# Expert results added to the output rows by accumulating, scattering DMAs

**Profiler page.** One profiled execution on the slowest core, in us unless ns is written; L12 is line 12 of the kernel. 1 busy time (PEld: TensorE's weight loads), 2 busy tenths in 40 slices (PEclk: granted clock), 3 DMA queues, 4 the chain that ended last, 5 costly groups with the idle time before them and its releaser, 6 DMA issues.

```text
span 217.7 us, 3705 instructions
## 1 busy us (share of the span) xinstructions
PE 207.3 (95%) x1239; PEld 169.5 (78%) x1239; DVE 163.4 (75%) x407; ACT 126.6 (58%) x237; POOL 95.5 (44%) x86
## 2 busy tenths in 40 slices
PE   7899999999999988999999999999999999999891
PEld 3598887767677856789999997787788777877770
DVE  0746779998886867689897978986968698855382
ACT  2135355655636333624977724988999799897200
POOL 0330471739646678546052000147254645586200
PEclk9999999999999999999999999999999999999999
DMA  5999999500004370000006305997989996822104
GB/s 155 302 416 413 407 421 418 239 2 0 2 3 154 137 281 8 3 0 0 2 3 236 152 0 187 356 307 262 331 300 309 351 308 232 260 73 59 36 18 151
DMA packets 10195, 39.70 MB, mean 182 GB/s; under 512 B 1152, under 2 KB 4288, under 8 KB 7872
## 3 DMA queue, kind: packets, MB, share of 16 engines
q1 hardware_dynamic: 10176, 39.46, 51.1%
HBM read 37.06 MB, written 0.82 MB: 174 GB/s over the span
## 4 chain that ended last, share of the span: by engine, by line
PE 75%; DVE 10%; ACT 4%; issue 4%; DMA 3%; POOL 2%; SPq 0%; ACTq 0%; DVEq 0%
PE psum L532 14%; PE psum L534 14%; PE psum L533 14%; PE psum L458 8%; PE psum L444 6%; PE psum L669 3%; DMA xres<-in_x 3%; PE psum L621 2%; PE psum L526 2%; PE psum L645 2%; PE psum L430 2%; DVE st L910 1%; PE psum L470 1%; DVE nz L937 1%; PE psum L502 1%
## 5 line engine op out<-in xcount | busy, mean ns | idle before, releaser
L1257 POOL TENSOR_TENSOR we_lo<-we,whi 128x1024 fp32r<-128x1024 f32 x16 | 41.6, 2608 | 59.4 <-ACT whi L848 59.4
L848 ACT CAST whi<-we 128x1024 fp32r<-128x1024 f32 x48 | 49.3, 1049 | 9.7 <-PE psum L534 9.7
L1165 DVE TENSOR_TENSOR we_lo<-we,whi 128x1024 fp32r<-128x1024 f32 x32 | 40.1, 1285 | 1.4 <-ACT whi L848 1.3
L532 PE MATMUL psum<-whi,xgh 128*96 128x512 f32 x64 | 25.8, 404 | 0.0
L534 PE MATMUL psum<-whi,xgl 128*96 128x512 f32 x64 | 25.2, 394 | 0.0
L533 PE MATMUL psum<-we_lo,xgh 128*96 128x512 f32 x64 | 25.2, 393 | 0.0
L1216 POOL TENSOR_SCALAR ve<-mv 100x2 f32<-100x2 f32 x20 | 7.6, 380 | 33.1 <-DVE mv L913 33.0
L444 PE MATMUL psum<-featA,wsm 128*128 128x200 f32 x96 | 18.4, 338 | 0.7 <-ACT featA L725 0.7
L532 PE MATMUL psum<-whi,hTh 128*96 128x256 f32 x64 | 18.2, 284 | 0.0
L534 PE MATMUL psum<-whi,hTl 128*96 128x256 f32 x64 | 18.0, 281 | 0.0
L533 PE MATMUL psum<-we_lo,hTh 128*96 128x256 f32 x64 | 17.9, 280 | 0.0
(11 more groups left out here) (153 smaller groups left out, 513.0 us busy)
## 6 DMA issues: line engine op xcount, KB each, us to landing
we<-in_w_moe SPq DMA_DIRECT2D x16, 1024.0 KB, 7.4
we<-in_w_moe SPq DMA_DIRECT2D x16, 512.0 KB, 5.5
region<-in_ctx_tok SPq DMA_DIRECT2D x2, 768.0 KB, 15.4
we<-in_ctx_tok SPq DMA_DIRECT2D x2, 768.0 KB, 21.3
we<-in_w_moe SPq DMA_DIRECT2D x1, 1536.0 KB, 21.3
rn_all<-eo SPq DMA_DIRECT2D x16, 96.0 KB
region<-in_ctx_feat SPq DMA_DIRECT2D x2, 722.0 KB, 14.1
we<-in_ctx_feat SPq DMA_DIRECT2D x2, 722.0 KB, 18.8
```

What stands on the lines that cost most here:

```text
L532: mm(ps, a_hi, b_hi, start=first, stop=False)
L848: nc.scalar.copy(whi[e % 2][:, cols], we[:, e % RING, cols]).then_inc(done["wh" + part], 1)
L1165: v_.tensor_tensor(we_lo[:, e % RING, cols], we[:, e % RING, cols], whi[e % 2][:, cols].bitcast(F32), ALU.subtract).then_inc(done["wl" + p ...
L1257: g_.tensor_tensor(we_lo[:, e % RING, cols], we[:, e % RING, cols], whi[e % 2][:, cols].bitcast(F32), ALU.subtract).then_inc(done["wlD"], 1)
```

**Timings so far.**

- time, median of 3 runs: 218.9 us (218.55 to 219.73)
- the profiled execution's own time: 219.51 us
- its span: 217.7 us
- TensorE busy: 207.3 us (95%)
- VectorE busy: 163.4 us (75%)
- ScalarE busy: 126.6 us (58%)
- GpSimd busy: 95.5 us (44%)
- granted TensorE clock: full in all slices
- TensorE in the chain that ended last: 75%

**Computes.**

```python
cap = int(s * F_C / e)                              # 12
scores = jax.nn.softmax(logits, axis=-1).transpose(0, 2, 1)
topk_w, topk_idx = jax.lax.top_k(scores, cap)
x_tok = jnp.take_along_axis(hidden_states[:, None, :, :], topk_idx[..., None], axis=2)
g = jnp.einsum('becd,efd->becf', x_tok, Wg)
u = jnp.einsum('becd,efd->becf', x_tok, Wu)
h = jax.nn.gelu(g, approximate=False) * u
eo = jnp.einsum('becf,edf->becd', h, Wd) * topk_w[..., None]
flat = flat.at[flat_idx].add(eo.reshape(-1, d))     # rows of the picked tokens
return out + shared                                 # and x is added outside
```

**Patch.** The output rows are first stored with the residual and the shared expert in them, as soon as all four additions `y` are done. Each expert's 96 rows of `eo` are then added to the rows of the output in memory by one indirect DMA that GpSimd issues, with the row numbers from `rows3`. An add waits for the one before it, since two experts may pick one token. `eo` has four places in place of two. The moves to `eo_all`, the matrices `wsel`, the steps `col`, `scat` and `fin` and the stores at the end are gone. The core of the diff:

```diff
+EO = 4
...
+hET.14@0 D.13@5 G.15@2 U.15@6 hET.15@7 D.14@3 D.15@0 keep.8@5 keep.9@7
...
+wlG.0 wlU.0 xgl0.1 xgl1.0 sel.3 hsl.5 xgl0.2 xgl1.1 top3.0 hsl.6 hsl.7 xgl1.2 xgl0.3 xgl1.3 score3.0 wlU.1 wlG.1 y.0
+y.1 y.2 hE.0 wlG.2 y.3 hEl.0 wlU.2 hE.1 wlG.3 wlU.3 hE.2 hEl.1 wlU.4 wlG.4 wlG.5 hEl.2 hE.3 wlU.5 hEl.3 hE.4 wlU.6
...
+add.0 wlD.3 add.1 wlD.4 add.2 wlD.5 add.3 wlD.6 add.4 wlD.7 add.5 wlD.8 add.6 wlD.9 add.7 wlD.10 add.8 wlD.11 add.9
+wlD.12 add.10 wlD.13 add.11 wlD.14 add.12 wlD.15 add.13 add.14 add.15
...
+            ov = out.rearrange("b t d -> t b d")
             for e in range(E):
                 if e + RING + 1 < E:
                     load_up(e + RING + 1)
-                sp.wait_ge(done["eo"], e + 1)
                 if e == 0:
-                    sp.wait_ge(done["sd"], PAIRS)
-                r0 = (e % HALF) * CAP
-                sp.dma_start(eo_all[r0:r0 + CAP, e // HALF], eo[:, e % 2, :]).then_inc(d_mv[e % 2], 16)
+                    for j in range(PAIRS):
+                        sp.wait_ge(done["y"], j + 1)
+                        sp.dma_start(ov[:, pair(j), :], xres[:, pair(j), :]).then_inc(d_base, 16)
                 if e + RING < E:
                     load_down(e + RING)
-            ov = out.rearrange("b t d -> t b d")
-            for j in range(PAIRS):
-                sp.wait_ge(done["fin"], PAIRS + j + 1)
-                sp.dma_start(ov[:, pair(j), :], xres[:, pair(j), :]).then_inc(d_out, 16)
-            sp.wait_ge(d_out, 16 * PAIRS)
+            sp.wait_ge(d_base, 16 * PAIRS)
+            sp.wait_ge(d_add, 16 * E)
...
                 mm(ps[0:SLOTS, 0:E], top3[:].rearrange("p c b -> p (c b)"), cst[:, C_EMASK:C_EMASK + E],
+                   start=True, stop=True)
+                mm(ps[0:SLOTS, E:2 * E], pick3[:].rearrange("p c b -> p (c b)"), cst[:, C_EMASK:C_EMASK + E],
                    start=True, stop=True).then_inc(done["slot"], 1)
...
-            def scat(n):
-                hf, j = n // PAIRS, n % PAIRS
-                for r in range(2):
-                    eng.wait_ge(d_mv[r], 16 * (hf + 1) * (HALF // 2))
-                eng.wait_ge(done["wsel"], 1)
-                ps = take_bank(eng, "scat", n)
-                for i in range(2):
-                    b = 2 * j + i
-                    last = mm(ps[0:T, i * D:(i + 1) * D], wsel[:, hf, b, :], eo_all[:, hf, b, :],
-                              start=True, stop=True)
-                last.then_inc(done["scat"], 1)
...
             def eo_(e):
                 eng.wait_ge(done["D"], e + 1)
-                if e >= 2:
-                    eng.wait_ge(d_mv[e % 2], 16 * (e // 2))
-                else:
+                if e >= EO:
+                    eng.wait_ge(d_add, 16 * (e - EO + 1))
+                elif e == 0:
                     eng.wait_ge(done["score3"], 1)
-                act(eo[:, e % 2, :], bank("D", e)[0:SLOTS, 0:D], ACT.Copy,
+                    eng.wait_ge(done["shG"], 2 * KF)
+                    eng.wait_ge(done["shU"], 2 * KF)
+                act(eo[:, e % EO, :], bank("D", e)[0:SLOTS, 0:D], ACT.Copy,
                     scale=score3[:, e:e + 1]).then_inc(done["eo"], 1)
...
+                mine = cst[:, C_BATCH:C_BATCH + B].unsqueeze(1).to_broadcast([P, CAP, B])
+                v_.tensor_tensor(top3[:], top[:, 0:CAP].unsqueeze(2).to_broadcast([P, CAP, B]), mine, ALU.mult)
+                v_.tensor_tensor(pick3[:], tixf[:, 0:CAP].unsqueeze(2).to_broadcast([P, CAP, B]), mine,
                                  ALU.mult).then_inc(done["top3"], 1)
...
             def score3_(_):
                 eng.wait_ge(done["slot"], 1)
-                v_.tensor_copy(score3[:], bank("slot", 0)[0:SLOTS, 0:E]).then_inc(done["score3"], 1)
-            def wcol_(_):
-                eng.wait_ge(done["col"], 1)
-                v_.tensor_copy(wcol[:].rearrange("p h b -> p (h b)"),
-                               bank("col", 0)[0:HALF * CAP, 0:2 * B]).then_inc(done["wcol"], 1)
-            def wsel_(_):
-                eng.wait_ge(done["wcol"], 1)
-                eng.wait_ge(done["sd"], 2)
-                for hf in range(2):
-                    for b in range(B):
-                        last = v_.tensor_scalar(wsel[:, hf, b, :], cst[0:HALF * CAP, C_KEY:C_KEY + T],
-                                                wcol[:, hf, b:b + 1], None, ALU.is_equal)
-                last.then_inc(done["wsel"], 1)
+                v_.tensor_copy(score3[:], bank("slot", 0)[0:SLOTS, 0:E])
+                v_.tensor_scalar(rows3[:], bank("slot", 0)[0:SLOTS, E:2 * E], cst[0:SLOTS, C_SLOT:C_SLOT + 1], None,
+                                 ALU.add).then_inc(done["score3"], 1)
...
+            def add(e):
+                eng.wait_ge(done["eo"], e + 1)
+                if e == 0:
+                    eng.wait_ge(done["score3"], 1)
+                    eng.wait_ge(d_base, 16 * PAIRS)
+                else:
+                    eng.wait_ge(d_add, 16 * e)
+                g_.indirect_dma_start(out.rearrange("b t d -> (b t) d"),
+                                      bass.IndirectOffsetOnAxis(ap=rows3[:, e:e + 1], axis=0),
+                                      eo[:, e % EO, :], None, compute_op=ALU.add).then_inc(d_add, 16)
```

More of the change, by code:

```diff
@@ L43 @@
 C_ONES = C_BATCH + B
-C_VEC = C_ONES + T
+C_SLOT = C_ONES + T
+C_VEC = C_SLOT + 1
 C_END = C_VEC + 5 * KD
@@ L86 @@
 shG.5@3 shU.4@4 scT.0@1 shU.5@6 shG.6@7 shU.6@2 bc.0@0 shU.7@1 bc.1@5 bc.2@3 shG.7@4 ga0.0@0 ga0.1@7 sd.0@5 ga1.0@6
[L87 to L92, removed]
+ga0.2@2 ga1.1@4 bc.3@0 sd.1@3 ga1.2@7 ga0.3@6 slot.0@0 ga1.3@2 sd.2@4 sd.3@1 G.0@7 U.0@6 G.1@2 hET.0@0 U.1@5 D.0@7
+G.2@6 U.2@0 hET.1@2 G.3@5 hET.2@7 D.1@6 U.3@0 G.4@2 D.2@6 U.4@5 hET.3@7 G.5@0 U.5@2 hET.4@6 D.3@7 G.6@5 U.6@0 D.4@2
+hET.5@7 G.7@6 hET.6@5 U.7@0 D.5@6 D.6@7 U.8@2 G.8@5 hET.7@6 U.9@0 D.7@7 hET.8@5 G.9@6 G.10@2 U.10@6 D.8@5 hET.9@0
+G.11@3 U.11@2 hET.10@7 G.12@6 D.9@3 U.12@2 hET.11@0 D.10@5 hET.12@7 G.13@6 D.11@2 U.13@3 G.14@0 hET.13@6 U.14@7 D.12@3
+hET.14@0 D.13@5 G.15@2 U.15@6 hET.15@7 D.14@3 D.15@0 keep.8@5 keep.9@7
 """
@@ L113 @@
 hlo.3 lsh.0 hs.2 slo.5 score.0 hsl.1 hs.3 sc.0 dix.0 hs.4 hsl.2 sel.0 hsl.3 sel.1 hs.5 hs.6 xgl0.0 hs.7 hsl.4 sel.2
[L114 to L118, removed]
+wlG.0 wlU.0 xgl0.1 xgl1.0 sel.3 hsl.5 xgl0.2 xgl1.1 top3.0 hsl.6 hsl.7 xgl1.2 xgl0.3 xgl1.3 score3.0 wlU.1 wlG.1 y.0
+y.1 y.2 hE.0 wlG.2 y.3 hEl.0 wlU.2 hE.1 wlG.3 wlU.3 hE.2 hEl.1 wlU.4 wlG.4 wlG.5 hEl.2 hE.3 wlU.5 hEl.3 hE.4 wlU.6
+wlG.6 wlG.7 hE.5 hEl.4 hE.6 wlU.7 wlU.8 hEl.5 hEl.6 wlG.8 wlU.9 wlG.9 hE.7 hEl.7 hE.8 wlG.10 wlU.10 hEl.8 hE.9 wlG.11
+wlU.11 wlG.12 hE.10 hE.11 hEl.9 wlU.12 wlG.13 hEl.10 wlU.13 hE.12 hEl.11 wlU.14 wlG.14 hEl.12 hE.13 hEl.13 hE.14
+wlG.15 wlU.15 hEl.14 hE.15 hEl.15
 """
@@ L122 @@
 rs3.0 x3m.0 rs2.2 rs4.0 x2a.2 rs3.1 x3m.1 rs2.3 rs4.1 x2a.3 rs3.2 x3m.2 rs3.3 x3m.3 rs4.2 rs4.3 wlD.0 wlD.1 wlD.2
-wlD.3 wlD.4 wlD.5 wlD.6 wlD.7 wlD.8 wlD.9 wlD.10 wlD.11 wlD.12 wlD.13 wlD.14 wlD.15
+add.0 wlD.3 add.1 wlD.4 add.2 wlD.5 add.3 wlD.6 add.4 wlD.7 add.5 wlD.8 add.6 wlD.9 add.7 wlD.10 add.8 wlD.11 add.9
+wlD.12 add.10 wlD.13 add.11 wlD.14 add.12 wlD.15 add.13 add.14 add.15
 """
@@ L129 @@
     "x2Tc", "f1": "f1c", "f2": "sum3", "hT": "hTc", "sd": "y", "bc": "sel", "shG": "gel", "shU": "hs", "lg":
[1 row of a table removed]
-    "hET": "hEl", "D": "eo", "scat": "fin"
[2 rows of a table added]
 }
@@ L186, in xattn_moe @@
             "slab_p", 4 * KS * T + 4 * S, [("p2T", [P, 4, KS, T], F32), ("masks", [P, 2, 2, S], F32)],
-            [("hlo", [P, KD, NT], F32R), ("eo", [SLOTS, 2, D], F32)])
+            [("hlo", [P, KD, NT], F32R), ("eo", [SLOTS, EO, D], F32)])
         m1 = wsm[:, W_Q1T]
@@ L193, in xattn_moe @@
         featA = sb("featA", [P, KD, NT])
-        (featB,), (hs0_lo,), (wsel,) = slab("slab_b", KD * NT, [("featB", [P, KD, NT], F32)],
-                                           [("hs0_lo", [P, KF, 4 * T], F32R)],
-                                           [("wsel", [HALF * CAP, 2, B, T], F32)])
+        (featB,), (hs0_lo,) = slab("slab_b", KD * NT, [("featB", [P, KD, NT], F32)],
+                                   [("hs0_lo", [P, KF, 4 * T], F32R)])
         vbuf = sb("vbuf", [T, B, D])
@@ L203, in xattn_moe @@
                                            [(n, [P, KF, 4 * T], F32R) for n in ("hs1_hi", "hs1_lo")])
-        eo_all = rn_all[0:HALF * CAP]
         rn = rn_all[0:T]
@@ L272, in xattn_moe @@
         bsel = sb("bsel", [P, B, T], BF16)
-        bcol = sb("bcol", [P, B], BF16)
-        wcol = sb("wcol", [HALF * CAP, 2, B])
+        pick3 = sb("pick3", [P, CAP, B])
+        rows3 = sb("rows3", [SLOTS, E], U32)
         psum = stack.enter_context(nc.psum_tensor("psum", [P, BANKS, 512], F32))
@@ L281, in xattn_moe @@
         d_x = [sem(f"d_x{j}") for j in range(PAIRS)]
-        d_cst, d_w1, d_v1, d_w2, d_row, d_gate, d_sh, d_out = (
-            sem(n) for n in ("d_cst", "d_w1", "d_v1", "d_w2", "d_row", "d_gate", "d_sh", "d_out"))
+        d_cst, d_w1, d_v1, d_w2, d_row, d_gate, d_sh = (
```

(28 more changed lines are left out.)

**Predicted.** The serial chain of adds behind the last burst was taken as the bound: six links of 4.1 us from 194.64 end at 219.2 us; about 0.5 to close the program and 1.2 from span to time give 221 us, range 213.5 to 229.

**Effect.** The edit cost 9.3% of the run time.

The kernel became slower: 242.21 us median of 4 runs (238.57 to 245.96) against 219.31 us, a ratio of 1.093 with a 95% interval of 1.081 to 1.106. Two of the four runs, 243.42 and 245.96 us, count as slow (over 1.5% above the fastest) and are left out of the ratio, so it is smaller than that of the medians. The profiled execution took 241.0 us, its span is 238.8 us (217.7 before).

A forecast was written before the change was run, and what follows sets the result against it.

The forecast's parts named there:

- An add that waits for the one before costs about 4.1 us (a link): Accumulating DMAs: issue, read, add and landing of one, estimated at 0.8 + 3.35 = 4.1 us.
- In the middle the chain keeps up with the experts: Middle of the expert loop: experts end some 4.4 us apart, so adds of 4.1 us each do not lag.
- six results left at 194.6 us: End of the expert loop: last six results come as a burst from 194.64 us; their adds end at 219.2 us.
- A split of a down weight behind an add may hold TensorE for a microsecond, which the chain hides: Late in the burst: GpSimd's 2.64 us split, in order behind an add, may hold TensorE for a microsecond, hidden by the chain.
- what is lost earlier is not on the path: Expert loop before the burst: what VectorE and TensorE lose there was claimed not to be on the path; no size given.
- The old tail of some 12 us goes: Behind the last eo: scaling, move, selection products, additions and stores, some 12 us to the end, all go.
- The way to the other side, a link of 3 us: Chain of adds: 96 KB is half a store, six adds end at 212.6 us, time about 214.5; faster had chance 0.33.
- a link of 5 us, at 226 us: Chain of adds: at 5 us for each add the time is 226 us; beyond that the chain lags already in the middle.
- between span and time the forecast took 1.2 us: After the span's end: 1.2 us added to get from span to measured time.

**Why the prediction was wrong.**

It named the right direction and the right place, the chain of adds, but 221 us in place of 242, with a range that ended at 229.

**An add that waits for the one before costs about 4.1 us (a link): right as a sum, where no weights are loaded beside it.** With all adds behind the last split, sixteen in a row stood 4.18 us apart. The estimate was 0.8 us to issue, from the move of `eo`, and 3.35 us to land, from an output store of the kernel before. The parts were others: an issue took 1.4 us, the add had landed 3.4 us after the start of its issue, and 0.8 us more went by before the next one started. That the sums agree is in part luck. The Trainium skill, "DMA: Bandwidth & Descriptors", section "Anatomy of one DMA — SWDGE (gpsimd) path", gives 2.0 us fixed plus the bytes over 436 GB/s, by which I estimate 2.2 us for 96 KB. The trace has 2.7 us between the end of one issue and the start of the next, which is more, and the trace's figure is the one to use; no run here shows which part of it is constant.

**In the middle the chain keeps up with the experts: this is the step that failed.** The 4.1 us were taken for every link, though the early adds go out while weights are loaded. With the chain kept and GpSimd's splits left out, so that nothing else stood on GpSimd in the loop, the links were 8.0 to 9.5 us long for the first four and 4.18 on average from 194.1 us, after the loads had ended. The forecast also put the wait of the first add for the stores of the base rows (the output rows with the residual and the shared expert) at nothing: in the kernel after the first result was there at 139.4 us, but the first add went out at 147.8, since it had to wait until those stores had landed beside the same loads, 7.9 us after the last of them was issued. The prediction saw six results left at 194.6 us; the run with the splits left out had ten adds left at 194.1 us, and nine links of 4.18 us and 3.9 us from the start of the last add to the end of the span make 235.6, which is where it ended.

**This is the main cause of the measured outcome: the serial chain of adds, whose links double beside the weight loads.** With the chain kept and GpSimd's splits left out the expert loop was as fast as before (last result at 205.9 us, 205.6 before), and the kernel still took 237.78 us. The other way round, with the wait between the adds taken away and the splits kept, the span fell from 238.8 to 226.8 us, which is 12.0 of the 21.1 us that the change had cost. In the run with the splits left out the core's DMA engines were busy at a share of 0.99 and moved 381 GB/s beside the long links, and 0.22 and 26 GB/s beside the short ones, while TensorE, VectorE and ScalarE worked about as much beside both.

**A split of a down weight behind an add may hold TensorE for a microsecond, which the chain hides, and what is lost earlier is not on the path: wrong in size.** GpSimd works in order, so a split stood behind an add that stood behind a landing, and TensorE waited 14.8 us for splits in the kernel after; its loop ended 22.4 us later than before. With the wait between adds taken away the kernel still took 228.68 us against 219.59 for the kernel before: GpSimd then needed 4.6 us on average for an add and a split (73.6 us for sixteen), where an expert had taken 4.4. With the wait taken away and three tiny operations in place of each split, which with the adds occupied GpSimd about as long (74.5 us), the loop still ended at 218.1 us in place of 221.0, though VectorE's splits were no longer slowed; so that GpSimd is occupied is most of it, and what VectorE's slower splits add stays open. With all adds moved behind the last split the loop ended at 206.2 us, so the adds' place in GpSimd's order is what slowed it. Either of the two, the chain alone (span 235.6 us, with GpSimd's splits left out) or the order alone (226.8, without the wait), makes the kernel slower than before (217.7); together they gave 238.8, since most of the loop's loss is hidden under the chain.

**The old tail of some 12 us goes: right, but it is replaced.** Behind the last result 10.8 us remain in the kernel after, about two and a half links.

**The way to the other side, a link of 3 us: no run showed one.** The shortest landing was 3.2 us from the start of an issue, and where an add waited for the one before it came at least 4.0 us after it. The forecast also named a link of 5 us, at 226 us, with the remark that beyond it the chain lags in the middle. That remark is the mechanism that happened; the price beside it was too low, as it counted six links still. One small term was off as well: between span and time the forecast took 1.2 us, from a median over several executions, and the profiled executions have 1.8 us before (219.51 - 217.7) and 2.2 after (241.0 - 238.8).

What stays open: what in a DMA's path makes a landing 7 to 9 us long beside the loads was not tried. And TensorE's granted clock fell in the loop of the kernel after: it was 0.50 of full, the lower of its two levels (1.2 of 2.4 GHz), from 170.5 to 178 us, behind ten microseconds (160 to 170) in which TensorE was busy for 5.7. The means of the loop's products grew by 4 to 16 ns against the kernel before, 3.5 us over the 384 of them, which are part of the loop's loss. With GpSimd's splits left out, and with all adds behind the last split, TensorE waited 1.2 us in the loop and the clock stayed full in it.

**What to carry to other kernels.**

A DMA that must wait for the one before is a chain: price one link in the stage where it runs, beside the traffic that is there, and count all links from the first one's real start, not from the last burst. An engine that works in order is no place for a wait on a landing if work for the bottleneck stands behind it. Work that removes a tail of 12 us is dear if it brings an engine to 4.6 us for each expert where an expert takes 4.4.

**What the runs showed of the hardware.**

A split of VectorE and one of GpSimd, both with two inputs on chip, did not run side by side. In the kernels before and after, 29 pairs of their records overlap, and in each the later one ends 1.1 to 1.2 us (VectorE's) or 2.2 to 2.6 us (GpSimd's) after the end of the other, about what it takes alone (1.2 and 2.4 us). In the kernel after, a VectorE split that takes 1.2 us alone took 4.52, until 1.1 us after GpSimd's split ended (at 151.89). The timeline of that kernel:

```profile
147.79 1.65 POOL L1221 DMA_INDIRECT out<-eo,rows  x1 [4.37 <-DMA out<-xres]
148.46 4.52 DVE L1117 TENSOR_TENSOR we_lo<-we,whi 128x1024 fp32r<-128x1024 f32 x1 [0.25 <-ACT whi L822]
148.95 2.94 POOL L1209 TENSOR_TENSOR we_lo<-we,whi 128x1024 fp32r<-128x1024 f32 x1
```

With GpSimd's splits left out no VectorE split took more than 1.226 us, adds or not; with the splits kept and all adds behind the last of them the longest was 2.125. The Trainium skill, "SBUF — State Buffer", section "Who interferes with whom", says that a VectorE instruction with two SBUF inputs contends with a GpSimd instruction that reads SBUF, and that the one to issue second blocks. The kernel before agrees: in all 16 of its pairs the record that starts first ends first. In the kernel after two of 13 pairs go the other way, both right behind an add, and the lines above show one: VectorE's record starts 0.5 us ahead of GpSimd's split, while the add was being issued, and yet it is the one that stands. Why it does was not tried.
